# Combine weights spread over an expert's rows by SBUF-to-SBUF broadcast DMAs instead of a TensorE product, and a third PSUM pair for the up products

**Trace summary.** One profiled execution on the slowest core, in us unless ns is written; L12 is line 12 of the kernel. 1 busy time (PEld: TensorE's weight loads), 2 busy tenths in 40 slices (PEclk: granted clock), 3 DMA queues, 4 the chain that ended last, 5 costly groups with the idle time before them and its releaser, 6 DMA issues.

```text
span 123.1 us, 1927 instructions
## 1 busy us (share of the span) xinstructions
PE 112.3 (91%) x584; PEld 94.7 (77%) x584; DVE 92.9 (75%) x259; ACT 65.7 (53%) x144; POOL 50.2 (41%) x45
## 2 busy tenths in 40 slices
PE   5989989979969999999999998969998969999990
PEld 5879968949959889798988887848875748888860
DVE  2678878808998639896799994898999958766442
ACT  4255997476359182747583335328954265644500
POOL 2241903199934806230250230182453547566400
PEclk9999999999999999999999999999999999999999
DMA  3997699950033000000000000000000000020002
GB/s 105 334 367 235 258 413 426 409 204 7 0 66 134 0 0 0 0 0 0 5 0 0 0 3 0 0 0 0 5 0 0 0 0 3 0 88 3 5 0 85
DMA packets 4067, 9.71 MB, mean 79 GB/s; under 512 B 852, under 2 KB 2520, under 8 KB 4056
## 3 DMA queue, kind: packets, MB, share of 16 engines
q1 hardware_dynamic: 3768, 9.45, 20.7%
q10 hardware_dynamic: 288, 0.13, 0.4%
HBM read 9.06 MB, written 0.52 MB: 78 GB/s over the span
## 4 chain that ended last, share of the span: by engine, by line
PE 37%; DVE 33%; DMA 11%; issue 7%; ACT 7%; POOL 2%; DVEq 1%; ACTq 0%
DMA cT<-in_ctxT 9%; PE ps_x L962 6%; PE ps_s L892 5%; PE ps_s L894 5%; PE ps_s L893 5%; DVE attn_scale L663 4%; DVE chunk_max L637 3%; PE ps_x L946 3%; DVE y L683 3%; DVE stats L599 2%; PE ps_x L1041 2%; DMA x_sb<-in_x 2%; PE ps_x L1062 2%; POOL rstd L366 2%; PE ps_x L1064 2%
## 5 line engine op out<-in xcount | busy, mean ns | idle before, releaser
L962 PE MATMUL ps_x<-pT,cN 128*128 128x256 f32 (+1 forms) x104 | 26.9, 381 | 0.2
L416 POOL TENSOR_TENSOR z_lo<-probs,z_hi 128x512 fp32r<-128x512 f32 x11 | 14.2, 1293 | 13.9 <-ACT z_hi L515 13.9
L962 PEld LDWEIGHTS ps_x<-pT,cN 128*128 128x128 f32 (+1 forms) x104 | 17.7, 190 | 2.0 <-issue 0.7
L452 ACT ACTIVATE probs<-ps_s,neg_max 128x800 f32<-128x800 f32 (+2 forms) x21 | 14.6, 705 | 4.1 <-DVE neg_max L643 3.9
L946 PE MATMUL ps_x<-ident,probs 128*128 128x128 f32 (+1 forms) x104 | 16.0, 274 | 0.5 <-ACT probs L452 0.5
L637 DVE TENSOR_REDUCE chunk_max<-ps_s 128x1 f32<-128x800 f32 (+2 forms) x21 | 14.3, 708 | 2.6 <-PE ps_s L894 2.4
L790 DVE TENSOR_TENSOR probs<-probs,ps_s 128x512 f32<-128x512 f32 (+1 forms) x17 | 11.0, 654 | 6.6 <-PE ps_s L894 4.7
L366 POOL TENSOR_TENSOR rstd<-vareps,neghalf 128x2 f32<-128x2 f32 (+1 forms) x7 | 6.3, 900 | 23.3 <-DVE vareps L605 23.3
L464 ACT COPY pT<-ps_x 128x512 f32<-128x512 f32 x16 | 9.4, 586 | 11.2 <-PE ps_x L946 11.1
L509 ACT ACTIVATE probs<-ps_s 128x512 f32<-128x512 f32 (+1 forms) x19 | 10.9, 579 | 8.3 <-PE ps_s L894 8.1
L892 PE MATMUL ps_s<-yT_hi,w_hi 128*128 128x512 f32 x36 | 14.8, 412 | 0.5 <-DVE probs L790 0.5
(11 more groups left out here) (128 smaller groups left out, 228.3 us busy)
## 6 DMA issues: line engine op xcount, KB each, us to landing
cN<-in_ctxN SPq DMA_DIRECT2D x4, 768.0 KB
cT<-in_ctxT SPq DMA_DIRECT2D x3, 800.5 KB, 11.0
w_raw<-in_w1T SPq DMA_DIRECT2D x1, 576.0 KB, 11.1
w_raw<-in_w3T SPq DMA_DIRECT2D x1, 576.0 KB, 12.0
w_raw<-in_w2T SPq DMA_DIRECT2D x1, 576.0 KB, 3.6
out_T<-xnT SPq DMA_DIRECT2D x4, 128.0 KB, 1.8
cT<-in_ctxT SPq DMA_DIRECT2D x1, 400.0 KB, 3.9
x_sb<-in_x SPq DMA_DIRECT2D x2, 128.0 KB, 3.0
```

Source lines behind the costliest of these rows:

```text
L416: nc.gpsimd.tensor_tensor(z_lo[:, k, :], z[i % Z_RING], z_hi[:, k, :].bitcast(F32), ALU.subtract).then_inc(s_zlo, 1)
L452: nc.scalar.activation(probs[:, b % 2, qt, a:e].rearrange("p (k w) -> p k w", k=banks), chunk_scores(s, c), ACT.Exp, bias=neg_max[:, s:s + 1],
L962: ins = nc.tensor.matmul(ps_o[:, 0:SEQ], cN[0:r, b, t * D:(t + 1) * D], pT[0:r, g % PT_RING, n * SEQ:(n + 1) * SEQ], start=(t == 0), stop= ...
```

**Starting point.**

- time, median of 3 runs: 124.19 us (124.06 to 124.36)
- profiled execution, span of its instructions: 123.1 us
- granted TensorE clock: 1.000 of full speed
- TensorE busy: 112.3 us (91%)
- VectorE busy: 92.9 us (75%)
- ScalarE busy: 65.7 us (53%)
- GpSimd busy: 50.2 us (41%)
- DMA moved: 9.71 MB

**Reference program.**

```python
x = x + tanh(g_xattn) * attention(layernorm(x), ctx, Wq, Wk, Wv)
h = layernorm(x)                                  # [1024, 128]
weights, idx = gate(h, w_gate)                    # 4 of 16 experts, from the 2 best of 4 groups
combine = (one_hot(idx, 16) * weights[..., None]).sum(1)      # [1024, 16]
g = silu(einsum('th,efh->tef', h, w1_e))
u = einsum('th,efh->tef', h, w3_e)
routed = einsum('tef,ehf,te->th', g * u, w2_e, combine)
x = x + tanh(g_ffn) * (routed + shared(h))
```

**Change tried.**

`spread_weights` and its 0/1 matrix are gone. The router writes the weights once, `turn_comb` turns them into 16 rows of PSUM and ScalarE copies these to SBUF (`combT`, 16 partitions). SyncE then issues eight transfers for each half, all on its queue; each takes two rows of `combT` and writes each of them to 64 partitions of its own 128x512 buffer, in space that the attention no longer needs. `combine` waits for its transfer. The two PSUM banks of the spread weights become a third pair for the up products. The second half's weights are turned in step 8 instead of step 10; in VectorE's order the first two gates, the residual and the norm of the last batch stand before the first combines, and step 8's gate is in its regular place.

```diff
+H_RING = 3
+TURN_COMB1 = LOGITS3 + 3
...
-        comb = sb("comb", [P, HTILES, P])
-        combT = sb("combT", [P, TOKENS], F32R)
-        sel = sb("sel", [P, EXPERTS * HIDDEN], F32R)
+        comb = sb("comb", [P, HALVES, HTILES, EXPERTS])
+        combT = sb("combT", [EXPERTS, TOKENS])
...
-        h1 = [ps_s[:, 0, :], ps_s[:, 1, :]]
-        h3 = [ps_s[:, 2, :], ps_s[:, 3, :]]
-        spread = [ps_t[:, 0, :], ps_t[:, 1, :]]
+        h1 = [ps_s[:, 0, :], ps_s[:, 1, :], ps_t[:, 0, :]]
+        h3 = [ps_s[:, 2, :], ps_s[:, 3, :], ps_t[:, 1, :]]
...
+            def weights(h):
+
+                sp.wait_ge(s_combT_sb, h + 1)
+                if h == 0:
+                    sp.wait_ge(s_pv, PAIRS * (BATCHES - 1))
+                else:
+                    sp.wait_ge(s_score, NCH * TILES)
+                for k in range(ROUTED):
+                    to = weight[h * ROUTED + k]
+                    rows = combT[2 * k:2 * k + 2, h * HTOK:(h + 1) * HTOK]
+                    sp.dma_start(to, rows.unsqueeze(1).broadcast_to([2, HIDDEN, HTOK])).then_inc(
+                        l_weight[h * ROUTED + k], 16)
+
+            weights(0)
+            weights(1)
...
             def combine(i):
 
                 if is_shared(i):
                     return
+                if i >= Z_RING:
+                    done = min(i - Z_RING + 1, STEPS - END_STEPS)
+                    dve.wait_ge(s_zhi, done)
+                    dve.wait_ge(s_zlo, done)
+                w = routed_steps(i) - 1
+                dve.wait_ge(l_weight[w], 16)
                 for n, m in enumerate(pieces(i)):
                     dve.wait_ge(s_gated, routed_steps(i) + n)
-                    dve.wait_ge(s_spread, routed_steps(i))
-                    nc.vector.tensor_tensor(z[i % Z_RING][:, m], gated[i % 2][:, m], spread[i % 2][:, m],
+                    nc.vector.tensor_tensor(z[i % Z_RING][:, m], gated[i % 2][:, m], weight[w][:, m],
                                             ALU.mult).then_inc(s_z, 1)
...
-            def spread_weights(i):
-
-                if is_shared(i):
-                    return
-                h = i // FT
-                pe.wait_ge(s_combT_sb, h + 1)
...
-                nc.tensor.matmul(spread[i % 2], sel[:, w_tile(i)], combT[:, h * HTOK:(h + 1) * HTOK],
-                                 start=True, stop=True).then_inc(s_spread, 1)
```

More of the change, by code:

```diff
@@ L163, in build @@
         out_sb = xnT
-        sel_raw = xn[:, :, :].rearrange("p a b -> p (a b)")
+        done_keys = cN[:, 0:BATCHES - 1, :].rearrange("p a b -> p (a b)")
+        done_scores = cT_lo[:, :, :].rearrange("p a b -> p (a b)").bitcast(F32)
+        done_hi = cT_hi[:, :, :].rearrange("p a b -> p (a b)").bitcast(F32)
+        ROUTED = FT - 1
+        weight = [done_keys[:, k * BANK:(k + 1) * BANK] for k in range(ROUTED)] \
+            + [done_scores[:, k * BANK:(k + 1) * BANK] for k in range(ROUTED // 2)] \
+            + [done_hi[:, k * BANK:(k + 1) * BANK] for k in range(ROUTED // 2)]
         ps_s = stack.enter_context(nc.psum_tensor("ps_s", [P, 4, BANK], F32))
@@ L187, in build @@
         s_consts = sem("s_consts")
-        s_sel = sem("s_sel")
         s_tg = sem("s_tg")
@@ L233, in build @@
         s_h3 = sem("s_h3")
-        s_spread = sem("s_spread")
+        l_weight = [sem(f"l_weight{k}") for k in range(HALVES * ROUTED)]
         s_silu = sem("s_silu")
@@ L304, in routed_steps, with gate_done @@
             return i + 1 - (i // FT + 1)
+        def gate_done(eng, i):
+            if is_shared(i):
+                eng.wait_ge(s_z, i + 1)
+            else:
+                eng.wait_ge(s_gated, routed_steps(i))
         def pieces(i):
@@ L391, in _ @@
                 cT_low(2, c)
[L393 to L401, removed]
             w_low(0)
@@ L506, in silu_of @@
                 if i >= 2:
-                    act.wait_ge(s_z, i - 1)
+                    gate_done(act, i - 2)
                 for m in pieces(i):
-                    nc.scalar.activation(silu[i % 2][:, m], h1[i % 2][:, m], ACT.Silu).then_inc(s_silu, 1)
+                    nc.scalar.activation(silu[i % 2][:, m], h1[i % H_RING][:, m], ACT.Silu).then_inc(s_silu, 1)
             def z_high(i):
@@ L518, in move_comb @@
                 act.wait_ge(s_combT, h + 1)
-                nc.scalar.copy(combT[:, h * HTOK:(h + 1) * HTOK], ps_t[:, 0, :]).then_inc(s_combT_sb, 1)
+                nc.scalar.copy(combT[:, h * HTOK:(h + 1) * HTOK], ps_m[0:EXPERTS, :]).then_inc(s_combT_sb, 1)
             for b in range(BATCHES):
@@ L567, in _ @@
                 silu_of(i)
+                if i == TURN_COMB1:
+                    move_comb(1)
                 if i == LOGITS3:
@@ L574, in _ @@
                     z_high(i - 1)
-                if i == FT:
-                    move_comb(1)
         @block.vector
@@ L695, in router_constants @@
             def router_constants():
-                nc.vector.memset(comb[:], 0.0)
                 link(nc.vector.memset(r_order[:], 0.0))
@@ L754, in router @@
                                                   ALU.subtract))
[L755 to L761, removed]
+                    nc.vector.tensor_tensor(comb[:, h, :, :], r_w[:], bc(r_winv[:], EXPERTS),
+                                            ALU.mult).then_inc(s_comb, 1)
             nc.vector.memset(cT_hi[:, :, KEYS:KEYS_EVEN].bitcast(F32), 0.0).then_inc(s_tailz, 1)
@@ L777, in gate @@
             def gate(i):
-                if i >= Z_RING:
+                if is_shared(i) and i >= Z_RING:
                     done = min(i - Z_RING + 1, STEPS - END_STEPS)
@@ L786, in gate @@
                     if is_shared(i):
-                        nc.vector.tensor_tensor(z[i % Z_RING][:, m], silu[i % 2][:, m], h3[i % 2][:, m],
+                        nc.vector.tensor_tensor(z[i % Z_RING][:, m], silu[i % 2][:, m], h3[i % H_RING][:, m],
                                                 ALU.mult).then_inc(s_z, 1)
                     else:
-                        nc.vector.tensor_tensor(gated[i % 2][:, m], silu[i % 2][:, m], h3[i % 2][:, m],
+                        nc.vector.tensor_tensor(gated[i % 2][:, m], silu[i % 2][:, m], h3[i % H_RING][:, m],
                                                 ALU.mult).then_inc(s_gated, 1)
@@ L847, in _ @@
                                                 ALU.subtract).then_inc(s_wglo, 1)
-                    if b == 3 and qt == 0:
-                        dve.wait_ge(s_fill, 5)
-                        nc.vector.tensor_copy(sel[:, :], sel_raw).then_inc(s_sel, 1)
             first = PAIRS * (BATCHES - 1)
@@ L864, in _ @@
             router(0, 3)
-            for i in range(1, STEPS):
-                if i != FT - 1:
-                    gate(i)
+            gate(1)
+            gate(2)
+            residual(3)
+            combine(1)
+            norm_y(3)
+            combine(2)
+            for i in range(3, STEPS):
+                gate(i)
                 combine(i)
[L869 to L872, removed]
                 if i == TURN_Y3 - 1:
@@ L877, in _ @@
                     router(1, 1)
-                if i == LOGITS3 + 2:
-                    gate(FT - 1)
+                if i == LOGITS3 + 1:
                     router(1, 2)
@@ L971, in attend @@
                     pe.wait_ge(s_qlo, NGROUP)
+                elif j < BATCHES - 1:
+                    pe.wait_ge(s_logit_sb, j)
                 else:
-                    pe.wait_ge(s_logit_sb, j)
+                    pe.wait_ge(s_combT_sb, 1)
                 for qt in range(QT):
@@ L999, in turn_comb @@
                 pe.wait_ge(s_comb, h + 1)
[L1000 to L1003, removed]
+                pe.wait_ge(s_logit_sb, BATCHES if h else BATCHES - 1)
                 for t in range(HTILES):
-                    ins = nc.tensor.transpose(ps_t[:, 0, t * P:(t + 1) * P], comb[:, t, :], ident[:, :])
+                    ins = nc.tensor.transpose(ps_m[0:EXPERTS, t * P:(t + 1) * P], comb[:, h, t, :], ident[:, :])
                 ins.then_inc(s_combT, 1)
@@ L1015, in up @@
                     pe.wait_ge(s_yTlo, QT)
-                if i >= 2:
-                    pe.wait_ge(s_silu, i - 1)
-                product(h1[i % 2], (w_hi[:, 0, w_tile(i)], w_lo[:, 0, w_tile(i)],
-                                    yT_hi[:, tok], yT_lo[:, tok])).then_inc(s_h1, 1)
[L1020 to L1026, removed]
-                                    yT_hi[:, tok], yT_lo[:, tok])).then_inc(s_h3, 1)
-            def spread_weights(i):
-                if is_shared(i):
-                    return
-                h = i // FT
-                pe.wait_ge(s_combT_sb, h + 1)
[L1035 to L1040, removed]
-                nc.tensor.matmul(spread[i % 2], sel[:, w_tile(i)], combT[:, h * HTOK:(h + 1) * HTOK],
-                                 start=True, stop=True).then_inc(s_spread, 1)
+                if i == H_RING - 1:
+                    pair_moved(pe, PAIRS * BATCHES - 2)
+                    pair_moved(pe, PAIRS * BATCHES - 1)
```

(16 more changed lines are left out.)

**After the run.** The kernel now needs 93.3% more time.

The changed kernel takes 239.81 us (median of 4 runs, 239.09 to 241.6), the kernel before 124.22 us in the same comparison. The ratio is 1.933, 95% interval 1.925 to 1.940: slower by 115.6 us.

A forecast was written before the change was run, and what follows sets the result against it. Queued weight transfers were to bound the kernel: start at 76.1 us, about 2 us landing, 79 us for 16 transfers, 5.3 us after the last combine and 1.1 us over the span gave about 164 us, range 120 to 243.

The forecast's parts named there:

- Direction, and the bound: Steps behind the attention: every combine waits for a transfer, 16 queued one behind the other; slower given 0.67.
- Two engines for each transfer: Weight transfers from `combT`: a source of only two rows is split over two engines, not 16.
- The rate of these two engines: Weight transfers: 26.6 GB/s for each engine, 53 GB/s together, so 4.9 us a transfer and 79 us for 16.
- The rest of the sum: Around the transfers: start at 76.1 us, about 2 us landing, 5.3 us after the last combine, 1.1 us over the span.
- tail: From the last combine to the end the kernel needs 5.3 us.
- The shared path: Weight transfers: both rows side by side share one reading path, 9.8 us each, about 243 us; no separate chance given.
- main case: Weight transfers: two engines at 53 GB/s together, 4.9 us each, about 164 us; slower as a whole given 0.67.
- The gain on the other side: Weight transfers over all 16 engines take 0.6 us, weights stay ahead, time falls to about 120.5 us; faster given 0.3.
- the 3.7 us of spread products: TensorE in the steps behind the attention: 16 spread products of 0.23 us each, removed by the change.

**Why the prediction was wrong.**

Main cause: the transfers that spread the weights move 26 GB/s, because each reads only two rows that lie side by side. A transfer of 256 KB takes 9.7 us, there are 16 of them one behind the other, and each of the 16 combines waits for one. With the rows of each transfer 16 partitions apart, and nothing else of the transfers changed, the kernel took 167.65 us instead of 239.81; with 16 rows for each transfer, eight partitions apart, 123.07 us, against 124.52 us for the kernel before beside it.

- *Direction, and the bound*: right. The prediction said that the transfers, not the engines, would set the pace, one after the other on one queue. After the change VectorE waits for transfers before each of the 16 combines, and 15 intervals between combines take 145.2 us.
- *Two engines for each transfer*: right. The prediction expected a transfer from two rows to be split over two engines. In 40 us of the stage 12.0% of 16 engines were busy, 1.9 engines, and every transfer landed in two parts; with four source rows it was 23.2% (3.7 engines) and four parts, with 16 rows 82.7% and 16 parts. The Trainium skill (DMA: Bandwidth & Descriptors, "Why a DMA increments its semaphore by 16 and not by 1") states that the engines used are the largest number up to 16 that divides the outermost size on both sides; the trace agrees in all three cases.
- *The rate of these two engines*: this is the step that failed. The prediction gave each of them the 26.6 GB/s that an engine had when all 16 loaded inputs, so 4.9 us for a transfer, 79 us for all and 164 us in total. Measured were 9.7 us: the two together got 26 GB/s, and a packet of 2 KB took 152 ns where nothing else moved. When two engines read rows 16 partitions apart a packet took 84 ns; when four read four neighbouring rows in step it took 293 ns and the four together moved 26 GB/s. So the rate belongs to the place that is read, not to the engine. The rest of the sum holds: the first weights 2 us after 76.1 us, 16 transfers of the measured 9.7 us, 5.3 us of tail and 1.1 us from span to time are 239.7 us, where 239.81 us were measured. (The stage in fact began 1.0 us earlier, and tail and rest were 0.4 and 0.8 us longer: that these cancel is luck.) The Trainium skill (SBUF — State Buffer, "Door 1: The DMA port swizzle") states that partitions 0 to 3 share one DMA port, with 27.6 GB/s measured for a transfer on them; the 26 GB/s here agree. By that table the rows 2k and 2k + 1 of a transfer always lie on one port, so the shared path could have been told from the diff.
- *The shared path*: the prediction had it as a second case, 243 us, and put its main case at 164 us. It was the right case, within 4 us; what was wrong is which of the two was taken for the likelier. (The terms as written add up to 163.4 us and about 242 us.)
- *The gain on the other side*: the prediction gave 120.5 us if the transfers kept ahead, by taking off the 3.7 us of spread products. That was too much. With 16 engines on each transfer, which took 1.3 us and not the predicted 0.6 us but kept ahead, the kernel took 123.07 us, 1.1% below the kernel before. With the transfers left out altogether it took 125.7 us: the turn of the second half's weights, moved from step 10 to step 8, held TensorE for 5.83 us, after which it ran at a granted clock of 0.50 for some microseconds. Turned in step 10 again, still without transfers, it took 122.9 us, 1.5 us under the kernel before. Of the other 2.2 us a part went into waits of TensorE for VectorE, ScalarE and GpSimd: 3.6 us in the stretch before the second half, where the kernel before had 1.65 us. The combine and the split on GpSimd also take longer since the weights are read from SBUF and not from PSUM (the split 1.60 us on the mean, against 1.30 us). That these account for all of it isn't shown.

**What to carry to other kernels.**

A broadcast between partitions of SBUF is priced by its source: count the source rows (they limited the engines that took part, to two, four and 16 here) and see where they lie (two and four neighbouring rows shared one read rate, 26 GB/s, while their engines were in step; rows 16 partitions apart did not). How near two rows may lie before they share wasn't tested. Repeating each row on more partitions, some way apart, is cheap where a transposition makes the rows anyway; here it ended all waits for the transfers but one of 0.20 us. And before products are taken off an engine, look for what it waits for next: it reaches that wait sooner, and moving the wait earlier in its program as well can cost more than the products gave (2.8 us here, with the transfers left out).

**What the runs showed of the hardware that was not expected.**

- Packets of 2 KB between partitions of SBUF took 84 ns where each engine read a place of its own, 152 ns where two engines read neighbouring rows and 293 ns where four did: 1.8 and 3.5 times as long, so that two or four engines together got 26 GB/s, about what one alone has (51 GB/s for two with the rows apart).
- With four engines on neighbouring rows the rate did not stay there. It was 26 GB/s while the four parts of a transfer landed within 0.2 us of each other, and 70 GB/s some 20 us later, when the parts of one transfer landed up to 11 us apart; with the second half's first transfer it fell back to 26 GB/s. The two engines of the changed kernel stayed at 25 to 28 GB/s through most of the stage.
- With its second operand in SBUF instead of PSUM, a VectorE product and a GpSimd product that reads SBUF took longer where they overlapped: 1.85 us instead of 1.30 us for the GpSimd one in such an overlap, 0.98 us instead of 0.69 us for the VectorE one on the mean of ten. With the operand in PSUM an overlap left both as they were.
- While TensorE waited for weights its granted clock fell: 0.65 on the mean from 85 to 125 us, where it was 1.00 from 75 to 118 us before the change, and 0.50 near the end. It cost little there, because the transfers set the pace; the last four matmuls took 2.07 us instead of 1.02 us.
